# A graph layer and a 16-expert layer on one core: blank rows written behind each expert's last token instead of over every expert's whole slot area

## The chip, the cores and the metric

The kernel runs on one core of one Trainium2 chip. The metric is the device time of one execution in microseconds. All times below come from three timed runs and from one execution taken by the hardware profiler.

## What is computed

There are 6250 nodes with 256 numbers each, 206250 edges sorted by their destination, and 16 experts. The reference, cut to what matters:

```python
def spmm(src, dst, val, h):                      # one hop of the graph
    return segment_sum(val[:, None] * h[src], dst, num_segments=6250)

h = layernorm(x); o = 0
for k in range(2):
    h = spmm(src, dst, edge_weight, h); o = o + h @ W[k]
x = x + o + bias
t = layernorm(x)                                  # the expert layer reads this
top, e = top_k(t @ gate_w + gate_b, 2); p = softmax(top)
moe = sum_k p[k] * (relu(t @ w1[e[k]] + b1[e[k]]) @ w2[e[k]] + b2[e[k]])
y = t + moe
x = x + (y - mean(y)) / sqrt(var(y) + 1e-5) * gamma + beta
```

## The kernel before

The program is written engine by engine, with semaphores between them. Its stages, in order:

**Start.** VectorE sets a tile `zeros` to 0 (L832). ScalarE issues `fill_window` for windows 0 and 1 (L680), waits for both and only then loads `x` (L687). SyncE loads parameters, edges and weights meanwhile. VectorE works out for each edge where its weight belongs in a dense matrix (`dedupe`), and TensorE, ScalarE and VectorE normalise and project the 49 row tiles of `x`.

**The dense matrix.** The 6250 x 6250 adjacency matrix lies in DRAM (`adj`) as 49 windows of 128 rows. A window is first filled with zeros by `fill_window` (3136 KB in runs of 224 numbers), then GpSimd writes its edges with indirect DMAs of 128 elements each (L650), 44 of them for window 0 and 33 for each later one, 1612 in all. GpSimd waits with window c until window c+1 is zero.

**Rows and columns.** TensorE goes through the windows in order (`sum_row`). SyncE waits for all writes of window w and then loads it in 7 pieces of 448 KB into a ring of 8 slots (L559); TensorE multiplies 49 blocks. A block costs one matmul of 512 columns where both hops are summed (w blocks, L1260) and one of 256 columns otherwise (49 - w blocks, L1263). Each matmul is recorded twice. Between two rows TensorE does column jobs (`sum_column`, L1273), whose 256 KB are loaded by SyncE from two windows (L562). How many come behind which row is fixed when the program is built (`plan_columns`). What is left of the columns comes last (`sum_last`, L1286).

**ScalarE's queue meanwhile.** In the order of windows c it issues the loads of the edges of window c (`load_ext`), the zero fill of window c+1, and, from c = 17 on, one `blank_slots` (L475). Each of these copies one expert's blank tile of 128 rows 50 times over the whole slot area of that expert, 6450 KB; a seventeenth blanks the spare tiles. A blank row holds zeros and an address to which the result of an unused row may go. The first numbers of the loop:

```python
if c - LEAD - 1 >= 12 and c - LEAD - 13 <= X:
    act.wait_ge(blank_out, 48)
    blank_slots(act, c - LEAD - 13)
```

**Tokens.** In 25 pairs of tiles the result is normalised and gated, the two chosen experts and the position in each are found, and GpSimd scatters the rows into `slot_in` (L661), at its expert's base plus its rank. Before the first scatter GpSimd waits for all 17 blanks. Between the pieces of the columns SyncE loads `w2` in 8 parts of 1024 KB (L571), the first of them right ahead of the pieces of the second pair.

**Experts.** From the counts VectorE and TensorE work out `step_row`: which 128 slots and which expert each of 113 steps takes. Then SyncE reads four expert numbers and loads four `w1` (L575, L578), waits for the blanks and the scatters, and for each step loads 128 slots `xs` (L592), `b2` (L593) and, from step 4 on, `w1`. TensorE turns `xs` (L1353), multiplies with `w1` (L1362) and `w2` (L1371). `xs` and `b2` of a step count on one semaphore `xs_in`, for which TensorE and VectorE both wait. GpSimd scatters the results to `moe_out`.

**Mix.** The two results of each token are added, normalised and stored.

Of the kernel before, what the change touches and what calls it, by code (L numbers as in the profile page):

```python
# [12 lines left out]
P = 128  # L13
# [22 lines left out]
ZS = 6  # L36
assert COLS * P >= NE and SUB * TWIN <= 1024
# [55 lines left out]
def plan_columns():  # L93
# [4 lines left out]
    for w in range(W):  # L98
# [5 lines left out]
        while w + 1 < W:  # L104
            b = min((level[a] for a in range(whole)), default=whole)
            a = next((a for a in range(whole) if level[a] == b and b < whole), None)
            if a is None or free + 4 * MM > until:
                break
            jobs.append((a, b))
            level[a] += 1  # L110
            free += 4 * MM
        after.append(jobs)
    return after, level
# [9 lines left out]
assert all(2 * max(a, n) >= 4 * W2_Y for a, n in enumerate(LEVEL))  # L123

X = 16
# [42 lines left out]
def column_blocks(a, b):  # L168

    return [(v, [s for s in (2 * b, 2 * b + 1) if v <= s]) for v in windows_of(a)]  # L170


def last_blocks(a):

    return [(v, max(v, 2 * LEVEL[a])) for v in windows_of(a)]
# [7 lines left out]
def build(nc, x, src, dst, edge_weight, gnn_w, gnn_bias, gate_w, gate_b, w1, b1, w2, b2, gamma, beta, out):  # L183
    ctx = ExitStack()
    with ctx:
# [106 lines left out]
        step_row = used[0:1, 2 * P:4 * P].bitcast(I32)  # L292
        idx_tmp = sb("idx_tmp", [P, 3, FIRST], I32)
        spare_at = sb("spare_at", [P, 2, FIRST], I32)

        zeros = sb("zeros", [P, 256])
# [15 lines left out]
        gamma_sb = sb("gamma_sb", [P, D])  # L312
        beta_sb = sb("beta_sb", [P, D])
# [40 lines left out]
        gw_in = sem("gw_in")  # L354
        ends_copied = sem("ends_copied")
# [47 lines left out]
        cumulated = sem("cumulated")  # L403
        steps_found = sem("steps_found")
# [5 lines left out]
        xs_in = sems("xs_in", XR)  # L410
        w1_in = sems("w1_in", 4)
# [49 lines left out]
        def fill_window(eng, w):  # L461
            wait(eng, zeroed[w % ZS], 16 * (w // ZS))
            eng.dma_start(adj_w[w, :, 0:W * P].rearrange("p (a b) -> p a b", b=224),
                          over(zeros[:, :], 0, [[0, W * P // 224], [1, 224]])).then_inc(zeroed[w % ZS], 16)

        def blank_slots(eng, e):

            first, tiles = (e * CAP, CAP // P) if e < X else (X * CAP, SPARE)
            span = P * ROW // 4
            target = slot_in[first:first + tiles * P, :].rearrange("r d -> (r d)").rearrange("(t a k) -> t a k", a=4, k=span)  # L470
            if e < X:
                source = bass.AP(blank.tensor, blank.offset + e * P * ROW, [[0, tiles], [span, 4], [1, span]])
            else:
                source = blank[X * P:FILLS * P, :].rearrange("r d -> (r d)").rearrange("(t a k) -> t a k", a=4, k=span)
            eng.dma_start(target, source).then_inc(slots_blank, 16)  # L475

        def piece_of(v, s0, s1):
            return adj_w[v, :, s0 * P:s1 * P]

# [11 lines left out]
        def _(sp):  # L491
# [13 lines left out]
            for target, row in ((bias_sb, gnn_bias), (gamma_sb, gamma), (beta_sb, beta), (gate_b_sb, gate_b)):  # L505
# [49 lines left out]
            for w in range(W):  # L555
# [4 lines left out]
                for a, b in COLUMNS[w]:  # L560
                    slot, arrived = next_slot()
                    sp.dma_start(slot[:, 0:4 * P].rearrange("p (n k) -> p n k", n=2),  # L562
                                 adj_w[2 * a:2 * a + 2, :, 2 * b * P:(2 * b + 2) * P].rearrange("n p k -> p n k")).then_inc(arrived, 16)
            for i, a in enumerate(ORDER):
# [9 lines left out]
            def expert_of(s):  # L574
                return sp.value_load(step_row[0:1, P + s:P + s + 1], min_val=0, max_val=X - 1)  # L575

            def load_w1(s, e):
                sp.dma_start(w1_r[s % 4], w1[bass.ds(e, 1)].rearrange("e (k p) f -> p (e k) f", p=P)).then_inc(w1_in[s % 4], 16)  # L578
# [8 lines left out]
            for s in range(STEPS):  # L587
                at = sp.value_load(step_row[0:1, s:s + 1], min_val=0, max_val=NSLOT - P)
                e = expert_of(s)
# [3 lines left out]
                sp.dma_start(b2_r[x8], b2[bass.ds(e, 1), :].partition_broadcast(P)).then_inc(xs_in[x8], 16)  # L593
                if s >= 4:
                    sp.wait_ge(up_done, s - 3)
                    load_w1(s, e)
# [17 lines left out]
        def _(pool):  # L614
# [38 lines left out]
            pool.wait_ge(slots_blank, 16 * (X + 1))  # L653
# [18 lines left out]
        def _(act):  # L672
# [6 lines left out]
            for w in range(2):  # L679
                fill_window(act, w)  # L680
# [48 lines left out]
            with act.If(slow):  # L729
# [7 lines left out]
                for e in range(X + 1):  # L737
                    blank_slots(act, e)
            with act.Else():
                for c in range(LEAD + 1, W):  # L740
# [52 lines left out]
            def keep_h(s):  # L793
                e = act.value_load(step_row[0:1, P + s:P + s + 1], min_val=0, max_val=X - 1)
# [6 lines left out]

            act.wait_ge(steps_ready, 1)
            keep_xs(0)
# [21 lines left out]
        def _(dve):  # L825
# [167 lines left out]
            def add_bias(g, row):  # L993
                dve.drain()
# [18 lines left out]
            def keep_column(q, a, last=False):  # L1013
                n = len(windows_of(a))
                dve.drain()
                dve.wait_ge(a_used, pieces(len(last_pieces(a)) if last else 1))
# [3 lines left out]
            dve.wait_ge(params_in, 96)  # L1020
            dve.wait_ge(ln_applied, W)
            q = 0
            for w in range(W):
# [5 lines left out]
                for a, b in COLUMNS[w]:  # L1029
                    keep_column(q, a)  # L1030
# [385 lines left out]
```

## Time and profile before

| what | value |
|---|---|
| three timed runs | 3153.56, 3154.45, 3157.36 us; median 3154.45 |
| profiled execution, its own time | 3153.9 us |
| its span, first to last instruction | 3152.0 us |
| mean granted TensorE clock | 0.946 of full |
| DMA moved | 675.29 MB, mean 214 GB/s |
| start to the first row of the matrix product | 162 us |
| rows and columns up to `sum_last` | 162 to 2250 us |
| tokens | 2250 to 2618 us |
| experts | 2618 to 3056 us |
| mix | to 3152 us |

The span is what the rows of the trace count in; 1.9 us of the execution lie outside it. The median of the runs is 0.55 us above the profiled execution. "Busy" of an engine is the sum of its instructions; a DMA's "landing" is the time from its issue to the moment its semaphore is complete.

### The profile page before, as it was taken

What the parts mean: (1) busy time and instruction counts of PE and PEld (TensorE: products, weight loads), DVE (VectorE), ACT (ScalarE), POOL (GpSimd) and SP (SyncE); (2) the same over time, 40 slices, a digit from 0 to 9 for tenths busy, and PEclk for the clock granted to TensorE, in tenths of its full rate; (3) what the DMA queues carried; (4) which work ended last, traced back from release to release, by engine and by line L of the source; (5) the groups of instructions that cost most, each with busy time, mean ns of one, the idle gap of its engine ahead of it and who ended that gap; (6) DMA issues with size and microseconds to landing.
All of it is one profiled execution on the core that took longest, in us unless ns stands there. A gap on an engine that the chain in (4) does not pass through costs nothing.

```text
span 3152.0 us, 35665 instructions
## 1 busy us (share of the span) xinstructions
PE 2756.7 (87%) x11082; PEld 1936.5 (61%) x11082; DVE 1254.9 (40%) x3060; ACT 363.9 (12%) x950; POOL 1771.7 (56%) x1835
## 2 busy tenths in 40 slices
PE   3996678587887789899999999999889996999985
PEld 1475555364655556566555555444578886999974
DVE  7566433243443424434444433300144333333338
ACT  2600000000000000000000000000034342333330
POOL 4777777777777777777777777730022223332220
PEclk9998888798999899999999999999999997999998
DMA  9796456878888888875666665332355546888865
GB/s 269 150 334 219 150 183 203 291 268 302 313 298 311 289 304 315 298 237 171 184 179 179 184 177 141 83 85 82 130 180 166 169 133 201 247 247 249 249 203 195
DMA packets 490717, 675.29 MB, mean 214 GB/s; under 512 B 91640, under 2 KB 397509, under 8 KB 488098
## 3 DMA queue, kind: packets, MB, share of 16 engines
q1 hardware_dynamic: 230888, 367.72, 38.1%
q10 hardware_dynamic: 197546, 276.62, 25.8%
q0 software_dynamic: 62096, 28.66, 3.6%
q8 instruction: 93, 1.52, 0.2%
q14 instruction: 94, 0.77, 0.1%
HBM read 476.41 MB, written 304.14 MB: 248 GB/s over the span
## 4 chain that ended last, share of the span: by engine, by line
PE 79%; DMA 9%; issue 5%; DVE 3%; DVEq 1%; ACT 1%; ACTq 1%; SPq 0%; POOL 0%; POOLq 0%
PE row L1260 32%; PE row L1263 15%; PE col L1286 8%; DMA room<-adj 8%; PE col L1273 7%; PE row L1362 6%; PE col L1371 6%; PE row L1223 2%; DMA adj<-zeros 1%; PE eq L1353 1%; DVEq L1193 1%; PE row L1315 1%; DVE room L1201 0%; DVE stats L1174 0%; ACTq L687 0%
## 5 line engine op out<-in xcount | busy, mean ns | idle before, releaser
L650 POOL DMA_INDIRECT adj<-tot_all,idx_all x1612 | 1554.3, 964 | 526.4 <-issue 488.1
L1260 PE MATMUL row<-room 128*128 128x512 f32 x2352 | 1038.9, 602 | 136.9 <-issue 136.2
L1260 PEld LDWEIGHTS row<-room 128*128 128x128 f32 x2352 | 454.1, 194 | 695.2 <-issue 692.8
L1263 PE MATMUL row<-room 128*128 128x256 f32 x2450 | 539.7, 380 | 4.8 <-DMA room<-adj 4.8
L1263 PEld LDWEIGHTS row<-room 128*128 128x128 f32 x2450 | 467.5, 191 | 90.1 <-issue 28.5
L1007 DVE TENSOR_TENSOR room<-row,room 128x256 f32<-128x256 f32 x49 | 20.8, 425 | 974.6 <-PE row L1263 974.6
L1273 PE MATMUL col<-room 128*128 128x256 f32 x1190 | 281.3, 396 | 102.7 <-DMA room<-adj 94.0
L661 POOL DMA_INDIRECT slot_in<-room,pos_t x98 | 95.4, 974 | 440.3 <-DVE pos_t L1104 417.5
L1273 PEld LDWEIGHTS col<-room 128*128 128x128 f32 x1190 | 234.0, 199 | 147.4 <-DMA room<-adj 100.5
L667 POOL DMA_INDIRECT moe_out<-room x113 | 120.6, 1067 | 317.9 <-DVE room L1161 313.8
L1286 PE MATMUL col<-room 128*128 128x256 f32 x1260 | 293.7, 392 | 6.3 <-DMA room<-adj 5.5
L1286 PEld LDWEIGHTS col<-room 128*128 128x128 f32 x1260 | 242.8, 196 | 40.0 <-issue 7.0
L1018 DVE TENSOR_TENSOR G<-col,G 128x512 f32<-128x512 f32 (+1 forms) x178 | 122.9, 690 | 349.7 <-PE col L1273 273.6
L754 ACT ACTIVATE tok_small<-tok_small 128x2 f32<-128x2 f32 (+1 forms) x25 | 5.1, 203 | 2105.1 <-DVE tok_small L1045 2104.9
L1362 PEld LDWEIGHTS row<-room 128*128 128x128 f32 x1808 | 219.6, 193 | 9.9 <-ACT room L791 2.5
L1362 PE MATMUL row<-room 128*128 128x128 f32 x1808 | 222.0, 276 | 1.9 <-ACT room L791 1.9
L1371 PE MATMUL col<-room 128*128 x904 | 213.9, 379 | 0.0
L1371 PEld LDWEIGHTS col<-room 128*128 128x128 f32 x904 | 162.9, 190 | 17.8 <-issue 0.3
L1161 DVE SCALAR_TENSOR_TENSOR room<-col,room 128x256 f32<-128x256 f32 x113 | 54.7, 484 | 268.5 <-PE col L1371 268.5
L798 ACT ACTIVATE room<-row,b_sb 128x128 f32<-128x128 f32 x452 | 129.4, 368 | 264.3 <-PE row L1362 264.3
L897 DVE TENSOR_TENSOR eq<-mine,key 128x1020 f32<-128x1020 f32 (+1 forms) x99 | 117.2, 1184 | 9.3 <-issue 1.2
L899 DVE TENSOR_TENSOR eq<-eq,ext 128x1020 f32<-128x1020 f32 (+1 forms) x99 | 117.2, 1184 | 8.4 <-issue 1.3
(174 smaller groups left out, 1614.4 us busy)
## 6 DMA issues: line engine op xcount, KB each, us to landing
room<-adj SPq DMA_DIRECT2D x422, 448.0 KB, 4.9
adj<-zeros ACTq DMA_DIRECT2D x45, 3136.0 KB, 19.3
slot_in<-blank ACTq DMA_DIRECT2D x16, 6450.0 KB
room<-in_L_ffn_w SPq DMA_DIRECT2D x113, 512.0 KB, 4.4
room<-adj SPq DMA_DIRECT2D x155, 256.0 KB, 6.4
adj<-tot_all,idx_all POOLq DMA_INDIRECT x1612
room<-slot_in SPq DMA_DIRECT2D x113, 129.0 KB, 2.7
room<-in_L_ffn_b SPq DMA_DIRECT2D x113, 128.0 KB, 4.0
```

The source lines that it names most:

```text
L650: pool.indirect_dma_start(adj[:, :], bass.IndirectOffsetOnAxis(ap=idx_all[:, col:col + 1], axis=0), tot_all[:, col:col + 1], None).then_in ...
L667: pool.indirect_dma_start(moe_out[:, :], bass.IndirectOffsetOnAxis(ap=xs[s % XR][:, D:D + 1].bitcast(I32), axis=0), ys[u], None).then_inc( ...
L798: last = act.activation(hT[s % 2][:, c, :], row_bank[s % 2][:, c * P:(c + 1) * P], ACT.Relu, bias=b1_sb[:, bass.ds(e * FH + c, 1)])
L897: dve.tensor_tensor(same, mine, over(key[:, :], TWIN + j + 1, [[1, m], [1, TWIN]]), ALU.is_equal)
L899: dve.tensor_tensor(same, same, over(weights, TWIN + j + 1, [[1, m], [1, TWIN]]), ALU.mult)
L1018: return dve.tensor_tensor(g_pair, col_bank[q % CB][:, 0:n * D].rearrange("p (n d) -> p n d", d=D), g_pair, ALU.add).then_inc(col_kept, 1)
L1260: last = pe.matmul(row_bank[w % 2][:, :].rearrange("p (h d) -> p h d", h=2), block_, yz(s), start=(s == 0), stop=(s == W - 1))
L1263: last = pe.matmul(row_bank[w % 2][:, D:2 * D], block_, yz(s)[:, 1, :], start=(s == 0), stop=(s == W - 1))
L1273: last = pe.matmul(col_bank[q % CB][:, n * D:(n + 1) * D], slot[:, at:at + P], yz(s)[:, 0, :], start=(s == blocks[0]), stop=(s == blocks[-1]))
L1286: last = pe.matmul(col_bank[q % CB][:, n * D:(n + 1) * D], slot[:, (s - s0) * P:(s - s0 + 1) * P], yz(s)[:, 0, :], start=(s == first[v]), ...
L1362: last = pe.matmul(row_bank[s % 2][:, c * P:(c + 1) * P], w1_r[s % 4][:, k, c * P:(c + 1) * P], xsT[s % 2][:, k, :], start=(k == 0), stop= ...
L1371: last = pe.matmul(col_bank[s % 2][:, 0:D], hT[s % 2][:, c, :], w2_sb[:, bass.ds(e * FH + c, 1), :], start=(c == 0), stop=(c == FH - 1))
```

## The change

- **Blanks.** `blank_slots` is gone. The spare tiles are blanked once by ScalarE at window 12 (`blank_spare`). For each of the 16 experts `blank_tail` writes one blank tile of 128 rows, 129 KB, starting at the first slot behind its last token. The address comes from the counts: TensorE sums them into one row, VectorE adds the expert's base (`fill_row`), and the issuing engine reads it with a value load. SyncE writes those of experts 0 to 7, ScalarE those of 8 to 15, after the counts are known (`tails_known`) and before the first step. SyncE waits for all 17 before it loads the first slots; GpSimd no longer waits for any.
- **Long runs.** `zeros` grows from 256 to 896 numbers per partition, and the fills of windows 0 and 1 are made in runs of 896 numbers instead of 224. All other fills keep 224.
- **First w1.** The first four `w1` loads and their value loads move from SyncE to ScalarE, behind its blanks.
- **gamma and beta** move into the space of `tot_all` and are loaded by SyncE in the token stage, ahead of the first `w2`, instead of at the start; VectorE waits for them ahead of its use of beta.
- **Semaphores.** `b2` gets semaphores of its own; TensorE waits for `xs` alone.
- The column jobs carry their first and last block instead of a pair number; the jobs themselves are the same.

```diff
+ZEROS = 7 * P
-        def fill_window(eng, w):
+        def fill_window(eng, w, run=224):
...
-        def blank_slots(eng, e):
-            first, tiles = (e * CAP, CAP // P) if e < X else (X * CAP, SPARE)
...
+        def blank_spare(eng):
+            eng.dma_start(slot_in[X * CAP:NSLOT, :], blank[X * P:FILLS * P, :]).then_inc(slots_blank, 16)
+
+        def blank_tail(eng, e):
+            at = eng.value_load(fill_row[0:1, e:e + 1], min_val=e * CAP, max_val=e * CAP + CAP - P)
+            eng.dma_start(slot_in[bass.ds(at, P), :], blank[e * P:(e + 1) * P, :]).then_inc(slots_blank, 16)
...
# SyncE
                 if i == 0:
                     sp.wait_ge(a_used, W * (W // PIECE) + sum(len(jobs) for jobs in COLUMNS))
+                    for target, row in ((gamma_sb, gamma), (beta_sb, beta)):
+                        sp.dma_start(target, as_row(row).partition_broadcast(P)).then_inc(affine_in, 16)
...
             sp.wait_ge(a_used, take())
+            sp.wait_ge(tails_known, 1)
+            for e in range(X // 2):
+                blank_tail(sp, e)
             sp.wait_ge(steps_ready, 1)
-            for s in range(4):
-                load_w1(s, expert_of(s))
             sp.wait_ge(slots_blank, 16 * (X + 1))
...
# GpSimd
-            pool.wait_ge(slots_blank, 16 * (X + 1))
...
# ScalarE
-                fill_window(act, w)
+                fill_window(act, w, ZEROS)
...
-                    if c - LEAD - 1 >= 12 and c - LEAD - 13 <= X:
+                    if c == LEAD + 8:
                         act.wait_ge(blank_out, 48)
-                        blank_slots(act, c - LEAD - 13)
+                        blank_spare(act)
...
+            act.wait_ge(tails_known, 1)
+            for e in range(X // 2, X):
+                blank_tail(act, e)
             act.wait_ge(steps_ready, 1)
+            for s in range(4):
+                load_w1(act, s, expert_of(act, s))
...
# VectorE
             dve.wait_ge(counted, 2)
+            dve.tensor_tensor(fill_row, row_bank[1][0:1, 3 * P:3 * P + X], slot_base[0:1, :], ALU.add)
+            dve.drain()
+            dve.memset(done[:], 0.0).then_inc(tails_known, 1)
...
# TensorE
             pe.wait_ge(counted, 1)
+            pe.matmul(row_bank[1][0:1, 3 * P:3 * P + X], ones[:, 0:1], routed[PAIRS % 2][:, 0, :], start=True, stop=True)
```

## Rows read from the trace of the kernel before

**Rows 1.** The page: busy time of each engine.

```profile
PE 2756.7 (87%) x11082; PEld 1936.5 (61%) x11082; DVE 1254.9 (40%) x3060; ACT 363.9 (12%) x950; POOL 1771.7 (56%) x1835
```

**Rows 2.** Stretches: PE, PEld, DVE, ACT, POOL busy; clock; DMA share; GB/s.

```profile
300.00:560.00 260.00, 179.84 (x678) 132.86 (x678) 106.69 (x177) 0.00 (x0) 197.78 (x204) 0.85 0.55 181
600.00:1300.00 700.00, 577.51 (x2028) 395.17 (x2028) 268.17 (x457) 0.00 (x0) 531.09 (x555) 0.91 0.85 298
1350.00:1600.00 250.00, 248.17 (x830) 157.13 (x829) 107.95 (x184) 0.00 (x0) 188.21 (x197) 1.00 0.65 193
```

**Rows 3.** Waits from 600 to 1300 us: total, times, longest.

```profile
PE col L1273 <- DMA room<-adj: 94.0, 11, 15.8
```

**Rows 4.** The blanks' line: duration min/median/max in ns, first and last issue.

```profile
L475 ACTq DMA_DIRECT2D slot_in<-blank x17: 7576/35887/49700, 534.3 to 1309.9; - x17
```

**Rows 5.** GpSimd's edge writes alone, counted from the start (x is the number issued).

```profile
0.00:306.40 306.40, 207.44 (x209) 0.95 0.85 242
0.00:725.40 725.40, 526.04 (x539) 0.90 0.74 230
0.00:808.80 808.80, 589.26 (x605) 0.89 0.76 239
0.00:1142.40 1142.40, 842.36 (x869) 0.90 0.79 258
```

**Rows 6.** SyncE's queue: issue of the pieces of window 15.

```profile
743.51 3.50 SPq L559 DMA_DIRECT2D room<-adj  x7
```

**Rows 7.** The chain that ended last: start, length, what.

```profile
311.15 6.80 PE row L1260 x10
...
1220.96 21.46 PE row L1260 x50
...
1243.74 31.52 DMA room<-adj
```

**Rows 8.** Three stretches: row 28; the columns before row 28; those before row 26.

```profile
1382.40:1415.70 33.30, 33.30 (x100) 18.75 (x99) 15.05 (x27) 0.00 (x0) 25.12 (x27) 1.00 0.68 210
1357.50:1381.80 24.30, 24.13 (x111) 21.20 (x112) 9.46 (x16) 0.00 (x0) 18.50 (x20) 1.00 0.73 218
1252.60:1291.90 39.30, 23.91 (x103) 20.42 (x103) 9.06 (x14) 0.00 (x0) 29.84 (x32) 0.83 0.85 290
```

**Rows 9.** Timeline of the start: VectorE's first finished columns, GpSimd's first edge write.

```profile
25.68 0.17 DVE L908 COPY_PREDICATED idx_all<-twin_of,spare_at 128x6 int32<-128x6 int32 x1
...
35.30 1.14 POOL L650 DMA_INDIRECT adj<-tot_all,idx_all  x1 [33.22 <-DMA adj<-zeros]
```

**Rows 10.** DMA queues from 5 to 30 us: packets, MB, share of 16 engines.

```profile
q10 hardware_dynamic: 6987, 6.57, 77.7%
q1 hardware_dynamic: 5253, 1.74, 29.9%
```

**Rows 11.** SyncE's DMA queue from 300 to 550 us, which loads pieces.

```profile
q1 hardware_dynamic: 9312, 22.42, 25.1%
```

**Rows 12.** The chain where the token stage begins.

```profile
2249.62 0.38 SPq L571
2250.05 6.33 DMA room<-adj
```

**Rows 13.** The chain where the expert stage begins.

```profile
2617.75 0.50 SPq L575
...
2622.82 0.27 SPq L588
...
2624.62 3.90 DMA room<-in_L_ffn_b
```

**Rows 14.** The timeline where VectorE takes up the counts.

```profile
2612.99 0.27 DVE L1121 TENSOR_SCALAR tot_all<-row 16x128 f32<-16x128 f32 x1
```

**Rows 15.** The page's DMA issues: KB each, median us to landing.

```profile
room<-in_L_ffn_w SPq DMA_DIRECT2D x113, 512.0 KB, 4.4
...
room<-slot_in SPq DMA_DIRECT2D x113, 129.0 KB, 2.7
```

More of the change, by code:

```diff
@@ L108, in plan_columns @@
                 break
-            jobs.append((a, b))
+            jobs.append((a, 2 * b, 2 * b + 2))
             level[a] += 1
@@ L112, in plan_columns @@
         after.append(jobs)
-    return after, level
+    return after, [2 * b for b in level]
 COLUMNS, LEVEL = plan_columns()
@@ L122 @@
 W2_Y = 8
-assert all(2 * max(a, n) >= 4 * W2_Y for a, n in enumerate(LEVEL))
+assert all(max(2 * a, n) >= 4 * W2_Y for a, n in enumerate(LEVEL))
 X = 16
@@ L165, in tok_shape, with column_blocks @@
     return (LASTR if v[-1] == W - 1 else P), len(v)
-def column_blocks(a, b):
-    return [(v, [s for s in (2 * b, 2 * b + 1) if v <= s]) for v in windows_of(a)]
+def column_blocks(a, s0, s1):
+    return [(v, range(max(s0, v), s1)) for v in windows_of(a)]
 def last_blocks(a):
-    return [(v, max(v, 2 * LEVEL[a])) for v in windows_of(a)]
+    return [(v, max(v, LEVEL[a])) for v in windows_of(a)]
 def last_pieces(a):
@@ L459, in load_ext, with expert_of, load_w1 @@
                     eng.dma_start(target, view).then_inc(ext_in[c % 3], 16)
-        def fill_window(eng, w):
+        def fill_window(eng, w, run=224):
             wait(eng, zeroed[w % ZS], 16 * (w // ZS))
-            eng.dma_start(adj_w[w, :, 0:W * P].rearrange("p (a b) -> p a b", b=224),
-                          over(zeros[:, :], 0, [[0, W * P // 224], [1, 224]])).then_inc(zeroed[w % ZS], 16)
-        def blank_slots(eng, e):
-            first, tiles = (e * CAP, CAP // P) if e < X else (X * CAP, SPARE)
[L469 to L475, printed above, removed]
+            eng.dma_start(adj_w[w, :, 0:W * P].rearrange("p (a b) -> p a b", b=run),
+                          over(zeros[:, :], 0, [[0, W * P // run], [1, run]])).then_inc(zeroed[w % ZS], 16)
+        def blank_spare(eng):
[3 more added lines that the diff above has]
+            eng.dma_start(slot_in[bass.ds(at, P), :], blank[e * P:(e + 1) * P, :]).then_inc(slots_blank, 16)
         def piece_of(v, s0, s1):
             return adj_w[v, :, s0 * P:s1 * P]
+        def expert_of(eng, s):
+            return eng.value_load(step_row[0:1, P + s:P + s + 1], min_val=0, max_val=X - 1)
+        def load_w1(eng, s, e):
+            eng.dma_start(w1_r[s % 4], w1[bass.ds(e, 1)].rearrange("e (k p) f -> p (e k) f", p=P)).then_inc(w1_in[s % 4], 16)
         def ring_count():
@@ L504, in _ @@
             sp.dma_start(gate_w_sb[:], gate_w.rearrange("(k p) e -> p k e", p=P)).then_inc(params_in, 16)
-            for target, row in ((bias_sb, gnn_bias), (gamma_sb, gamma), (beta_sb, beta), (gate_b_sb, gate_b)):
+            for target, row in ((bias_sb, gnn_bias), (gate_b_sb, gate_b)):
                 sp.dma_start(target[:], as_row(row).partition_broadcast(P)).then_inc(params_in, 16)
@@ L736, in _ @@
                 act.wait_ge(blank_out, 48)
-                for e in range(X + 1):
-                    blank_slots(act, e)
+                blank_spare(act)
             with act.Else():
@@ L993, in add_bias @@
             def add_bias(g, row):
+                if row is beta_sb:
+                    dve.wait_ge(affine_in, 32)
                 dve.drain()
@@ L1028, in _ @@
                 keep_row(w)
-                for a, b in COLUMNS[w]:
-                    keep_column(q, a)
+                for a, s0, s1 in COLUMNS[w]:
+                    keep_column(q, a, sum(len(blocks) > 0 for v, blocks in column_blocks(a, s0, s1)), 1)
                     q += 1
@@ L1294, in _ @@
                 sum_row(w)
-                for a, b in COLUMNS[w]:
-                    sum_column(q, a, b)
+                for a, s0, s1 in COLUMNS[w]:
+                    sum_column(q, a, s0, s1)
                     q += 1
```

55 lines of the change are left out of this document (28 added, 27 removed).

## The prediction

> **What bounds the kernel now.** I read the page first, then stretches by stage, the waits of two stretches, the chain that ended last, and at last the places that the change touches. The page says that TensorE is busy 87% of the span and that GpSimd is busy 56%: neither is full over the whole span [rows 1]. The stretches say where the gaps are: from 300 to 560 us TensorE works 180 of 260 us, from 600 to 1300 us 578 of 700, and from 1350 on 248 of 250 [rows 2]. So there are three regimes. Time that is lost before 1350 us is lost for good, because nothing later has slack; the end follows from when the rows get past 1350 us.
>
> In the first regime TensorE waits for GpSimd. GpSimd has issued the 209 writes of windows 0 to 5 by 306.4 us [rows 5], and TensorE starts row 5 at 311.15 [rows 7]: 4.8 us with SyncE's load between them, call it 5. In the second regime it is another wait: of TensorE's 122 idle us, 94.0 stand before 11 column jobs whose loads have not landed [rows 3]. DMA is at 0.85 share there, against 0.55 before and 0.65 behind [rows 2]. It is the stretch in which ScalarE issues its 17 blanks, 534 to 1310 us [rows 4]: 16 x 6450 KB = 106 MB written, of 675 MB in all. The load on the chain at 1243.74 takes 31.5 us to land [rows 7]. The clearest pair is the columns before row 26 (102 matmul records in 39.3 us, clock 0.83) and those before row 28, behind the last blank (110 records in 24.3 us, clock 1.00) [rows 8]: same kind of work, one with and one without the blanks beside it. The blanks delay GpSimd's signal as well: window 15's writes are issued by 725.4 us, SyncE issues its pieces only at 743.51 [rows 5, 6]: 18.1 us for a part of the way that took 4.8 in all at window 5.
>
> **The big term: no blanks beside the rows.** Without them a row starts at the later of "GpSimd done + 5" and "TensorE free". GpSimd's own pace is not in question: 264 writes from 808.8 to 1142.4 us [rows 5] are 1.264 us each, 41.7 us a window. For TensorE I use full clock: row 28 takes 33.3 us for 77 block units, 0.432 each, so row w takes (49 + w) x 0.432; a column record takes 24.3 / 110 = 0.22 us [rows 8]. A unit here is one block of one row, two records.
>
> GpSimd binds up to about window 25. It is ready at 1142.4 + 5 = 1147.4. Can TensorE be there? Window 17 is ready at 808.8 + 5 = 813.8; rows 17 to 24 are 556 units, 240 us, the columns between them 328 records (70, 78, 86, 94 by the plan), 72 us: 1126. Counted from window 23 (2 x 41.7 earlier, 1064.0) it is 145 units and 94 records, 83.3 us: 1147.3. That is a tie, so a slower clock behind small waits would show; I take 1 us off. From there GpSimd is ahead: window 27 is ready at 1230.8, TensorE gets to it at 1147.4 + 149 x 0.432 + 102 x 0.22 = 1234, and two windows later it is 10 us behind, for good. So: row 25 starts at 1147.4 instead of 1220.96 [rows 7], 73.6 us earlier, and the columns before row 26 take 22.4 instead of 39.3 us [rows 8], 16.9. Together 90.5, less 1 for the clock: **-89.5 us**. All later work is the same and stays without gaps.
>
> **The first fills.** GpSimd's first write comes at 35.30, released by the zero fill, and its first columns have been ready since 25.85 [rows 9]; the start of GpSimd shifts all of the above one to one, so 0 to 9.4 us can be had. In 5 to 30 us the two queues fill all engines. ScalarE's pays 25 x 16 x 0.777 / 6.57 = 47.3 us per MB of DMA engine time [rows 10]; SyncE's, with long packets, 250 x 16 x 0.251 / 22.42 = 44.8 [rows 11]. On 6.42 MB over 16 engines that is 1.0 us. Without gamma and beta 0.26 MB go, 0.8 us. The larger part is who goes first: SyncE's packets take 29.9% of 25 us, 7.5 us [rows 10], and packets four times as long on the other side let the fills have more of the engines. Lower bound 1 us, upper bound 9.4; I take 6, over half of the 7.5 and the two small terms: **-6 us**. The longer memset of `zeros` is hidden: ScalarE is still issuing earlier loads. The loads of SyncE that come later instead are edges and parameters that VectorE, busy without a pause there, needs later. A rule of the Trainium skill speaks against this part ("DMA: Bandwidth & Descriptors", section Specifications): a transfer runs at line rate from 512 B on, which runs of 224 numbers (896 B) satisfy already; by it longer runs give nothing, and the sum would be 3067.5. The rows do not quite agree, 47.3 against 44.8 us per MB, but that is a small difference and from mixed packets.
>
> **gamma and beta.** They stand in SyncE's queue ahead of the first `w2`, behind which the pieces come that TensorE waits for [rows 12]. Two more issues of 0.43 us (0.38 and a gap, [rows 12]) and 0.26 MB at 44.8 us per MB over 16 engines, 0.7: **+1.6 us**. Bounds 0 and 3.
>
> **The start of the experts.** Now the blanks are on the path. VectorE takes up the counts at 2612.99 [rows 14]; one more small operation (0.27 us, the one in that row) and a signal put the start of the tails at about 2613.4, and the steps behind them 0.4 later, which hides behind the tails. One value load and one DMA on SyncE: four took 2617.75 to 2622.82, 1.27 us each [rows 13]. Eight: 10.2 us, to 2623.6, on both engines at once. Landing 2.7 us (the slot load of the same 129 KB, [rows 15]): 2626.3. Before, two value loads and the `xs` load lay between 2622.82 and the `b2` issue at 2624.62 [rows 13]; `xs` is issued one issue, 0.5, ahead of that, so 1.3 us after the waits: 2627.6, and lands 2.7 later at 2630.3. Before, TensorE was released at 2624.62 + 3.90 = 2628.5 by `b2` [rows 13], for which it no longer waits. **+1.8 us**. Behind SyncE's waits stand `xs` and `b2` of all steps. Behind ScalarE's tails stand four `w1`, the first issued at 2623.6 + 1.3 and landed 4.4 later [rows 15], 2629.3, ahead of the first turned tile, and then its own copy of that tile: its issues last until 2623.6 + 4 x 1.27 = 2628.7, also ahead. The bounds: 1.0 us a tail and a landing of 2.0 give -1; 1.6 a tail and 5 landing give +7. No row shows a copy inside DRAM of this size; the nearest is the slot load.
>
> **Hidden or nothing.** GpSimd's dropped wait had been fulfilled since 1340 us. The extra matmul is beside VectorE's own work. The steps themselves are matmul without gaps.
>
> **Sum.** -89.5 - 6 + 1.6 + 1.8 = -92.1. The profiled execution took 3153.9, so 3061.8 for it; the median stood 0.55 higher: **3062.3 us**.
>
> **Rivals.**
> - *Half of the contention stays* (0.15). Zero fills, edges and pieces go on, and DMA share without blanks is still 0.55 to 0.65. If half of each column wait stays (some 8.5 us before rows 18, 20, 22, 24), 34 us less the 21 of room counted from window 17 shift row 25 by 13, and 8.5 stay before row 26: 3062 + 22 = 3084. Against it: 110 records without a gap at a DMA share of 0.73 [rows 8].
> - *The long runs give nothing* (0.15): the fills are bound by their bytes, 6.42 MB at the same rate, and SyncE's packets keep their turns. Then only the 0.8 of gamma and beta is left of the 6: 3067.5. For it: the two costs per MB differ by 5% only [rows 10, 11]. The 512 B rule above says the same.
> - *The tails cost more* (0.1): ScalarE's and SyncE's copies collide, or each lands in 5 us and takes 1.6 to issue: the upper bound of +7 instead of +1.8, 3067.5.
> - *More comes off* (0.06): the start shifts by 9 and the tails hide: 3055.
> - *Slower* (0.02): the column waits are the columns' own, from their short strided runs and the slots of the ring, and the blanks merely stand beside them. Then the rows gain nothing, the start is swallowed by the same waits, and gamma, beta and the tails at their upper bounds cost 3 + 6: 3163. It needs over 6.3 us of cost to be slower at all. The columns before row 28 [rows 8] speak against it.
> - The forecast itself: 0.52.
>
> A difference of 0.2%, 6 us, is about what a measurement of this kernel can tell from none. Only the slower rival and some mixture of it with "same" fall outside faster: 0.96 faster, 0.02 same, 0.02 slower. The range takes in half of the contention above. Below, the lower bounds of all terms (9.4 at the start, gamma and beta 0, tails -1, no loss of clock) give 3053.6; GpSimd also needed 271 us for its first 209 writes [rows 5, 9] where its pace makes 264, and these 7 may go too: 3046 to 3086.
>
> **What would show it.** The line of the blanks gone and total DMA near 572 MB. GpSimd's first write at about 29 us. No column wait on `adj` loads between 600 and 1300 us; instead waits of rows for GpSimd, 5 to 15 us every second row, dying out near window 25, at about 1140. `sum_last` starts near 2156 instead of 2250, the first `xs` turn about 95 less than now plus 3. The prediction is wrong if the waits before columns remain, if GpSimd's pace of 1.264 us changes with the DMA load, or if the sequence from counts to the first turn takes over 20 us.

## The result and the profile after

Four runs stand on each side. Before: 3153.56 to 3157.36 us, median 3154.84. After: 3075.42 to 3079.67 us, median **3077.61**. The ratio is 0.9754, 95% interval 0.9737 to 0.9771: 77.2 us faster. The forecast was 3062.3, 92.1 us faster, with a range of 3046 to 3086. Direction and range hold; 15 us of the gain did not come.

The page of the kernel after, profiled at 3076.55 us with a span of 3074.7 (engines, DMA totals, DMA issues with the median landing last):

```profile
PE 2756.6 (90%) x11084; PEld 1935.1 (63%) x11084; DVE 1252.5 (41%) x3062; ACT 363.2 (12%) x950; POOL 1769.5 (58%) x1835
...
DMA packets 483295, 571.74 MB, mean 186 GB/s; under 512 B 91737, under 2 KB 390438, under 8 KB 482819
...
adj<-zeros ACTq DMA_DIRECT2D x45, 3136.0 KB, 15.4
...
room<-adj SPq DMA_DIRECT2D x155, 256.0 KB, 3.1
room<-slot_in SPq DMA_DIRECT2D x113, 129.0 KB, 3.6
```

TensorE is busy for the same 2757 us as in [rows 1]: nothing was saved in work, only in gaps. The traffic fell from 675 to 571.7 MB, as foretold.

Stretches of the kernel after (PE, PEld, DVE, ACT, POOL busy; clock; DMA share; GB/s). The first two answer to [rows 2]; the next three are rows 17, 19 and 23 of the matrix; the last is the end of GpSimd's window 23:

```profile
300.00:560.00 260.00, 184.50 (x682) 134.93 (x683) 109.35 (x180) 0.00 (x0) 197.50 (x206) 0.85 0.57 182
600.00:1300.00 700.00, 638.12 (x2240) 429.70 (x2239) 299.61 (x504) 0.00 (x0) 531.04 (x555) 0.95 0.61 187
...
806.50:837.40 30.90, 30.76 (x98) 19.30 (x98) 5.31 (x8) 0.00 (x0) 23.31 (x25) 0.93 0.79 251
890.00:922.60 32.60, 32.49 (x98) 19.57 (x98) 7.55 (x10) 0.00 (x0) 24.67 (x27) 0.91 0.75 235
1061.80:1095.60 33.80, 33.59 (x98) 19.48 (x98) 10.28 (x14) 0.00 (x0) 25.57 (x28) 0.93 0.73 228
1045.00:1058.00 13.00, 11.86 (x55) 10.07 (x53) 1.03 (x4) 0.00 (x0) 9.95 (x11) 1.00 0.90 255
```

From 600 to 1300 us TensorE has 638 us of work instead of 578, and DMA is at 0.61 instead of 0.85. Its waits in that stretch (total, times, longest):

```profile
PE row L1274 <- issue: 57.0, 7, 14.5
...
PE col L1287 <- DVE room L1018: 4.9, 8, 0.6
```

No column waits for a load any more, where 94.0 us stood [rows 3]. What is left is seven waits of rows. The view names no releaser for them ("issue"). That they are waits for GpSimd's writes and SyncE's load behind them is read from the times: the six longest end 3.5 to 3.9 us after SyncE issues that window's pieces, and what SyncE had waited for is named:

```profile
SPq L568 <- DMA adj<-tot_all,idx_all: 31.7, 1, 31.7
```

That is SyncE's wait in the stretch from 1050 to 1060 us; it ends when GpSimd's writes of window 23 have landed. GpSimd's edge writes alone, counted from the start, to the end of windows 23 and 25:

```profile
0.00:1051.80 1051.80, 777.00 (x803) 0.92 0.66 201
0.00:1135.20 1135.20, 840.28 (x869) 0.93 0.66 199
```

The timeline: GpSimd's first write; then, at window 19 and again at window 23, ScalarE's fill of a later window and SyncE's issue of this window's pieces:

```profile
30.23 1.14 POOL L656 DMA_INDIRECT adj<-tot_all,idx_all  x1 [28.14 <-DMA adj<-zeros]
...
870.59 0.45 ACTq L468 DMA_DIRECT2D adj<-zeros  x1
...
886.27 3.49 SPq L568 DMA_DIRECT2D room<-adj  x7
...
1044.40 0.45 ACTq L468 DMA_DIRECT2D adj<-zeros  x1
...
1058.11 3.49 SPq L568 DMA_DIRECT2D room<-adj  x7
```

From the same timeline, for six odd windows of this one execution, all in us. The third column says how long before the end of the last write the last fill was issued, the fourth how long behind it SyncE issues the pieces:

| window | last write ends | last fill, before that | pieces, behind that |
|---|---|---|---|
| 5 | 300.0 | 23.0 | 1.2 |
| 17 | 801.8 | 16.2 | 1.2 |
| 19 | 885.1 | 14.5 | 1.2 |
| 21 | 968.5 | 10.6 | 3.2 |
| 23 | 1051.8 | 7.4 | 6.3 |
| 25 | 1135.2 | 1.0 | 5.1 |

The odd windows between 5 and 17 are like these two, 1.2 us.

The chain that ended last: row 25 and the columns before row 26, the end of row 48, and the start of the experts:

```profile
1148.08 21.68 PE row L1274 x50
...
1180.73 22.25 PE col L1287 x102
...
2160.00 0.45 PE row L1277 x2
...
2161.80 8.30 DMA room<-adj
...
2170.23 9.83 PE col L1300 x31
...
2527.71 0.29 SPq L477
...
2537.45 4.61 DMA slot_in<-blank
...
2543.40 5.37 DMA room<-slot_in
2548.91 0.68 PE eq L1368 x2
...
2555.42 3.46 PE row L1377 x16
```

These rows split the 77.3 us of span (3152.0 to 3074.7) by stage:

| stage | forecast | measured |
|---|---|---|
| GpSimd's first write, 35.30 to 30.23 | -6 | -5.1 |
| end of row 48 on top of it, 2249.6 to 2160.5 | -89.5 | -84.0 |
| columns behind row 48, gamma and beta in front | +1.6 | +3.5 |
| counts to the first turned tile | +1.8 | +5.9 |
| first product of step 1 at a mean granted clock of 0.57 instead of 1.00 | 0 | +1.4 |
| the rest, unassigned | 0 | +1.0 |

The end of row 48 before is where the chain leaves it, at the first issue of [rows 12]. The table is from one execution on each side, and its small rows are within what executions differ by. The end, behind the last store of the experts, took 94.8 to 99.4 us in twelve traces whose code for it is the same. From the end of row 48 to the counts it took 362.0 to 365.7 us in eight traces of kernels with gamma and beta at the same place; the kernel after has the highest of these, and before has 362.3, so the +3.5 of the third row may be anything from 0 to 3.5. The +1.4 stands in some of the traces only: that product takes 2.05 us in three kernels with the same four `w1` ahead of it (experiments 2, 6 and the first of 8) and 3.5 to 3.8 in others. Why is open.

### The profile page after: what moved, and what is told of

The parts are those of the page before. It is cut to its first block, busy times and chain, and to the rows that moved or that the text cites. A ratio compares the mean times of both kernels' runs of the same rounds, so it can differ in the third digit from the quotient of the medians.

```text
span 3074.7 us, 35870 instructions
## 1 busy us (share of the span) xinstructions
PE 2756.6 (90%) x11084; PEld 1935.1 (63%) x11084; DVE 1252.5 (41%) x3062; ACT 363.2 (12%) x950; POOL 1769.5 (58%) x1835
## 4 chain that ended last, share of the span: by engine, by line
PE 86%; issue 6%; DVE 4%; DVEq 2%; DMA 1%; ACT 1%; SPq 0%; ACTq 0%; POOL 0%; POOLq 0%
PE row L1274 34%; PE row L1277 17%; PE col L1287 8%; PE col L1300 8%; PE row L1377 7%; PE col L1386 6%; PE row L1237 2%; PE eq L1368 1%; PE row L1329 1%; DVEq L1207 1%; DVE room L1215 0%; DVE stats L1188 0%; DMA room<-adj 0%; DVE room L1018 0%; DMA base_row<-in_dst 0%
## 5 line engine op out<-in xcount | busy, mean ns | idle before, releaser
L1274 PE MATMUL row<-room 128*128 128x512 f32 x2352 | 1051.9, 608 | 148.6 <-issue 148.0
L1300 PE MATMUL col<-room 128*128 128x256 f32 x1260 | 294.0, 392 | 9.1 <-DMA room<-adj 8.4
L1287 PE MATMUL col<-room 128*128 128x256 f32 x1190 | 262.8, 380 | 8.5 <-DVE room L1018 8.5
L1300 PEld LDWEIGHTS col<-room 128*128 128x128 f32 x1260 | 243.1, 196 | 42.9 <-issue 9.9
L1287 PEld LDWEIGHTS col<-room 128*128 128x128 f32 x1190 | 224.9, 190 | 43.8 <-issue 13.7
L1386 PEld LDWEIGHTS col<-room 128*128 128x128 f32 x904 | 162.9, 190 | 17.7 <-issue 0.2
## 6 DMA issues: line engine op xcount, KB each, us to landing
adj<-zeros ACTq DMA_DIRECT2D x45, 3136.0 KB, 15.4
```

The source lines that it names most:

```text
L1274: last = pe.matmul(row_bank[w % 2][:, :].rearrange("p (h d) -> p h d", h=2), block_, yz(s), start=(s == 0), stop=(s == W - 1))
L1287: last = pe.matmul(col_bank[q % CB][:, n * D:(n + 1) * D], slot[:, at:at + P], yz(s)[:, 0, :], start=(s == blocks[0]), stop=(s == blocks[-1]))
L1300: last = pe.matmul(col_bank[q % CB][:, n * D:(n + 1) * D], slot[:, (s - s0) * P:(s - s0 + 1) * P], yz(s)[:, 0, :], start=(s == first[v]), ...
L1386: last = pe.matmul(col_bank[s % 2][:, 0:D], hT[s % 2][:, c, :], w2_sb[:, bass.ds(e * FH + c, 1), :], start=(c == 0), stop=(c == FH - 1))
```

## Experiments

**1. The blanks' traffic back, and nothing else.** ScalarE copies 16 x 6450 KB to a tensor that nobody reads, where the blanks used to stand. Two forms: the same long runs as before (33 KB), and rows of 1032 B.

```diff
+beside = dram("beside", (X * CAP, ROW))          # second form: ROW + 2, written in rows of ROW
...
+                    if 0 <= c - LEAD - 13 < X:
+                        copy_beside(act, c - LEAD - 13)
```

> The changed kernel plus the sixteen copies of 6450 KB each of the kernel before, at the same places of ScalarE's queue and in the same shape, but into a DRAM tensor that nobody reads. Theory 1 (traffic beside the rows): the column waits on adj loads come back, some 90 us of them between 600 and 1300 us, row 25 starts near 1220 less the 5 us of the earlier start, and the time is 3077.6 + 84 = about 3160 us. Rival (the gain came from elsewhere, such as GpSimd's dropped wait or the split semaphores): 3078 to 3085 us and no column waits.

Measured: 3158.52 us (3156.24 to 3167.47, 8 runs), ratio to before 1.0018 (1.0007 to 1.0028). The stretch of 600 to 1300 us, its waits, and its DMA (queue: packets, MB, share of 16 engines; issues with the median landing):

```profile
600.00:1300.00 700.00, 581.88 (x2027) 395.55 (x2026) 272.62 (x462) 0.00 (x0) 531.31 (x554) 0.91 0.85 298
```

```profile
PE col L1298 <- DMA room<-adj: 87.6, 14, 14.8
```

```profile
q10 hardware_dynamic: 58669, 139.88, 53.8%
...
room<-adj SPq DMA_DIRECT2D x71, 256.0 KB, 23.6
```

By its time this kernel is the same as before (0.2% above). It is the kernel before again, nearly number for number: 582 us busy against 578, DMA share 0.85, 87.6 us of column waits against 94.0 [rows 2, 3]. A column's 256 KB land in 23.6 us instead of 3.1. All of the gain of the rows is the traffic of the blanks. The tails and the moved loads are still in this kernel: its 3.6 us above before is about what they cost, less the earlier start.

> As the run before it, but the same bytes go in rows of 1032 bytes (destination rows 8 bytes apart) instead of long pieces. Theory 1a (what hurts is the DMA engines' time, bytes for bytes): at least as slow as the run with long pieces, 3160 us or more, since short packets cost more engine time per byte. Theory 1b (what hurts is how long one packet holds an engine before the other queue has its turn): the loads of pieces and columns land in under 15 us instead of 30, the columns hardly wait, and the time is 3085 to 3115 us.

Measured: 3415.05 us (3412.0 and 3418.1), ratio 1.0822 (1.08 to 1.0844). The same three views:

```profile
600.00:1300.00 700.00, 472.90 (x1661) 326.56 (x1661) 221.07 (x375) 0.00 (x0) 458.83 (x480) 0.83 0.87 218
```

```profile
DVE low L902 <- DMA ext<-in_edge_weight: 294.1, 7, 48.5
...
POOL adj L664 <- DMA adj<-zeros: 96.2, 4, 33.8
```

```profile
q10 hardware_dynamic: 101368, 97.47, 57.5%
...
room<-adj SPq DMA_DIRECT2D x57, 256.0 KB, 9.3
```

The same bytes cost 257 us more in short rows. Theory 1a's "3160 or more" covers this without having foreseen it; of theory 1b the landing holds and the time doesn't. The landing of columns did get shorter, 9.3 us, and no column waits for DMA: beside short packets SyncE's loads get through. But ScalarE's own queue now holds VectorE 294 us for edges and GpSimd 96 us for fills, because they stand in order behind the copies: three issues of the first edge load behind a copy, from 697 us on, hold ScalarE for 57 to 69 us each, where with long runs they take 0.3 to 0.7. A MB of ScalarE's queue, fills and edge loads included, costs 0.575 x 16 x 700 / 97.47 = 66 us of engine time, against 0.538 x 16 x 700 / 139.88 = 43 with long runs. So the form of the copies decides who waits, and the amount is not a matter of bytes alone.

**2. The first two fills in short runs.**

```diff
-                fill_window(act, w, ZEROS)
+                fill_window(act, w)
```

> The changed kernel with the first two zero fills in runs of 224 numbers again. Theory (the long runs bring the fills forward): GpSimd's first edge write comes at 34.5 us (35.3 less the 0.8 for gamma and beta) instead of 30.2, all rows come 4.3 us later, the time is about 3082 us. Rival (bytes only, both lengths run at line rate): the first write stays at 30 to 31 us and the time at 3078 us.

Measured: 3081.96 us (3081.52 to 3082.63), ratio 0.9767 (0.975 to 0.9783), 4.4 us above after. The timeline of GpSimd's first write:

```profile
34.85 1.14 POOL L656 DMA_INDIRECT adj<-tot_all,idx_all  x1 [32.77 <-DMA adj<-zeros]
```

It comes 4.6 us later than in the kernel after, and the time follows it one to one. Only 35.30 - 34.85 = 0.45 us is left for gamma and beta, which no longer lie beside the fills; in ten traces with the same long first fills the first write comes at 30.17 to 30.67, so 0.45 is no more than executions differ by. The two queues from 5 to 25 us (packets, MB, share of 16 engines), ScalarE's and SyncE's, first in the kernel after and then in this one:

```profile
q10 hardware_dynamic: 1887, 6.38, 80.2%
q1 hardware_dynamic: 2611, 1.33, 22.6%
```

```profile
q10 hardware_dynamic: 5162, 4.93, 72.7%
q1 hardware_dynamic: 4387, 1.48, 29.4%
```

A MB of ScalarE's queue costs 20 x 16 x 0.802 / 6.38 = 40.2 us of engine time with long runs and 20 x 16 x 0.727 / 4.93 = 47.2 with short ones. On 6.42 MB over 16 engines that is 2.8 us. SyncE's share also falls, from 29.4% to 22.6% of 20 us, 1.4 us. The 512 B rule that the forecast weighed ("DMA: Bandwidth & Descriptors", Specifications, in the Trainium skill) gives the wrong time here: it makes runs of 896 B and of 3584 B alike, and the first write comes at 34.85 against 30.23 us.

**3. gamma and beta later.** Their two loads move from ahead of the first `w2` (pair 0) to pair 8.

> The changed kernel with the loads of gamma and beta moved behind the eighth pair of tiles, when all of w2 is issued. Theory (they delay the pieces of the second pair): from the end of row 48 to the first long column sum it takes 6.9 us as before instead of 9.7, and the rest follows: 2.9 us less, 3074.8 us. Rival (the pieces wait for something else): 9.7 us stay, 3077.6 us.

Measured: 3076.49 us (3072.18 to 3077.88), ratio 0.9745 (0.9729 to 0.9761). The chain:

```profile
2163.83 0.45 PE row L1278 x2
...
2164.72 6.26 DMA room<-adj
```

The landing on the chain is 6.26 us again, near the 6.33 of [rows 12], instead of 8.30; from the end of row 48 to the long run of columns it is 6.8 us instead of 9.8. But the 9.8 of the kernel after is a high one: in the traces of the seven kernels of experiments 1 (long runs), 2, 4, 5, 7 and 8 (both), which load gamma and beta at the same place, this takes 8.6 to 9.0 us. So the two loads cost about 2 us, and 2.9 only in the one trace that the expectation was made from. In the time, 1.1 us lower, neither is told from the scatter.

**4. Two w1 first instead of four.** ScalarE loads `w1` of steps 0 and 1; SyncE those of steps 2 and 3, behind the slots of steps 1 and 2.

> The changed kernel, but ScalarE loads only the first two w1 ahead of the steps, SyncE the third and fourth behind the slots of steps 1 and 2. Theory (the four w1, 2 MB, are on the DMA engines when the first slots are loaded): the first slot load lands in 3 to 4 us instead of 5.4, the first turn comes about 2 us earlier after its issue. Rival (the slot load is slow by itself behind the tails): 5.4 us stay. Time 3075.6 or 3077.6 us; the profile decides.

Measured: 3074.87 us (3073.03 to 3077.2), ratio 0.9745 (0.9728 to 0.9761). The chain:

```profile
2536.03 5.16 DMA slot_in<-blank
...
2542.54 2.17 DMA room<-slot_in
```

The first slots land in 2.17 us instead of 5.37. This is clear of what executions differ by: with four `w1` ahead they land in 4.1 to 5.4 us in nine traces, with two in 2.17 here and in 2.12 in the kernel of experiment 9. The four `w1`, 2 MB, had been on the DMA engines at the same moment. The last tail still lands only after 5.16 us; this experiment doesn't touch it. The time is 2.7 us lower, which its scatter does not tell from none.

**5. No idle clock.** TensorE fills its waits before rows 4 to 23 with products of the identity and zeros into a bank that the row overwrites.

```diff
+                for _ in range(idle_mm.get(w, 0)):
+                    pe.matmul(row_bank[w % 2][:, :], ident[:], zeros[:, 0:512], start=True, stop=True)
```

> The changed kernel with 5 to 16 extra matmuls (identity times zeros, 0.86 us each, into the row's bank ahead of its first real one) where TensorE waits for a window's writes, in rows 4 to 23; they fill the waits but for some 2 us. Theory (the waits cost clock as well as themselves): rows 17 to 23 run at clock 1.00 instead of 0.91 to 0.93 and take 28 to 31 us instead of 31 to 34, row 25 starts 3 to 8 us earlier, 3070 to 3075 us. Rival (those rows are slow because their pieces land late): clock up, rows as long as before, 3077 us or more.

Measured: 3076.17 us (3070.14 to 3079.42), ratio 0.9741 (0.9724 to 0.9757), not told from the kernel after. Rows 17, 19, 23 and 25, and SyncE's issue of the pieces of window 25:

```profile
807.90:838.20 30.30, 30.21 (x98) 19.11 (x98) 2.33 (x3) 0.00 (x0) 22.98 (x25) 0.94 0.79 257
891.50:921.10 29.60, 29.43 (x98) 18.54 (x98) 7.48 (x9) 0.00 (x0) 22.43 (x24) 1.00 0.83 262
1062.20:1093.50 31.30, 31.15 (x98) 18.54 (x98) 10.63 (x13) 0.00 (x0) 23.68 (x26) 1.00 0.77 246
1148.60:1182.40 33.80, 33.65 (x98) 19.11 (x98) 12.57 (x15) 0.00 (x0) 25.58 (x28) 0.95 0.72 227
...
1142.87 4.72 SPq L568 DMA_DIRECT2D room<-adj  x7
```

Rows 19 and 23 take 29.6 and 31.3 us at full clock instead of 32.6 and 33.8 at 0.91 and 0.93. A clock that is lost behind short waits is real, 2 to 3 us a row. But row 25 gains nothing from it: TensorE is done with row 24 at 1146.1 and then waits until 1148.75 for window 25's own pieces, which SyncE issued 5.5 us behind GpSimd's last write (1137.4). Row 25 now has the lower clock itself, and row 48 ends 1025.4 us behind that write, where it was 1025.3 in the kernel after.

**6. Columns in the gaps.** The plan of column jobs may place a job one block wide, and also behind even rows, before which TensorE waits: 256 jobs instead of 153.

```diff
-        until = POOL_T0 + POOL_US * (chunk_at(w + 2) if w + 2 < W else COLS) + LANDING + LATE
+        due = POOL_T0 + POOL_US * (chunk_at(w + 2) if w + 2 < W else COLS) + LANDING
+        until = due + (LATE if w % 2 else 10.0)
...
+            s1 = min(level[a] + 2, w + 1)
+            if free + 2 * (s1 - level[a]) * MM > until:
+                break
+            jobs.append((a, level[a], s1))
```

> The changed kernel with column jobs behind even rows too, one block wide where only one is ready, so that the waits for GpSimd are filled with columns that otherwise come later. Theory (TensorE waits for GpSimd up to window 25, and the end follows from what is left to do then): about 23 more column blocks are done before row 25, row 48 ends 10 to 13 us earlier, 3065 to 3068 us. Rival (GpSimd's pace decides alone, or 100 more jobs cost VectorE and SyncE as much): 3075 us or more.

Measured: 3064.72 us (3061.78 to 3066.97), ratio 0.9708 (0.9692 to 0.9724): 12.9 us below after, and the intervals do not meet.

```profile
600.00:1300.00 700.00, 651.41 (x2258) 433.75 (x2259) 359.02 (x588) 0.00 (x0) 531.53 (x554) 0.97 0.61 190
```

TensorE works 651 of the 700 us instead of 638. The expectation had the gain mostly at the wrong place. Row 48 ends at 2163.3, not earlier than in the trace of the kernel after; GpSimd finished window 25 at 1141.8 in this execution instead of 1135.2, and counted from there row 48 ends 3.8 us earlier, not 10 to 13. What shrinks more are the columns behind it, because more of them were done in the waits: 339.3 us, where it is 347.9 in the kernel after and 344.2 to 347.9 in eight traces with the old plan.

**7. All fills in long runs.** `run=224` becomes `run=ZEROS` for every window.

> The changed kernel with all 49 zero fills in runs of 896 numbers. Theory (in rows 21, 23 and 25 GpSimd's signal is late by 3 to 5 us because a zero fill holds the DMA engines, and long runs take less engine time): fills land earlier, less engine share, the signal of window 23 comes up to 2 us after the last write instead of 6, up to 5 us less, 3073 to 3076 us. Rival (longer packets hold an engine longer against the small writes): the signal comes later, 3078 to 3085 us.

Measured: 3072.92 us (3070.4 to 3075.61), ratio 0.9737 (0.972 to 0.9753). DMA issues:

```profile
adj<-zeros ACTq DMA_DIRECT2D x45, 3136.0 KB, 11.6
```

A fill lands in 11.6 instead of 15.4 us. From 600 to 1300 us ScalarE's queue moves the same 55.14 MB in 21.6% of the engines' time instead of 26.9%: 43.9 us of engine time per MB instead of 54.6. The signal of window 23 is still 4.5 us late, and row 25 starts 10.0 us behind GpSimd's last write (1138.7) instead of 12.9; row 48 ends 3.1 us nearer to it. The shorter fill helps a little and is not the whole of it.

**8. Fills out of the way.** From window 12 on the fill waits until TensorE has taken the pieces of an earlier row, so that it does not lie on the last writes of an odd window. In the second form the products of experiment 5 are added.

```diff
                     if c + 1 < W:
+                        r = c - 6
+                        if r >= 6:
+                            act.wait_ge(a_used, (r + 1) * (W // PIECE) + sum(len(jobs) for jobs in COLUMNS[:r]))
                         fill_window(act, c + 1)
```

> The changed kernel, but from window 12 on ScalarE issues the zero fill of window c+1 only when TensorE has finished row c-6, so that it no longer lies on GpSimd's last writes of windows 21, 23 and 25. Theory (the fill delays the signal, the signal delays the rows): the pieces of window 23 are issued 1.3 us after GpSimd's last write instead of 6, those of window 25 too instead of 5, row 25 starts 3 to 7 us nearer to GpSimd's end of window 25 than 13.2 us, 3071 to 3075 us. Rival (only the slower clock behind waits counts): the signal comes early, but row 25 starts as late as before, 3077 us or more.

Measured: 3071.99 us (3066.81 to 3073.94), ratio 0.9735 (0.9722 to 0.9748). GpSimd to the end of window 25, SyncE's pieces of windows 23 and 25 in the timeline, and the chain at row 25:

```profile
0.00:1138.60 1138.60, 843.35 (x869) 0.93 0.63 196
```

```profile
1057.17 3.29 SPq L568 DMA_DIRECT2D room<-adj  x7
...
1139.96 3.41 SPq L568 DMA_DIRECT2D room<-adj  x7
```

```profile
1144.45 21.46 PE row L1277 x50
```

The last write of window 23 ends at 1055.4, that of window 25 at 1138.76. SyncE issues window 23's pieces 1.8 us behind the former instead of 6.3, and window 25's 1.2 us behind the latter. Row 25 starts 1144.45 - 1138.76 = 5.7 us behind GpSimd instead of 1148.08 - 1135.20 = 12.9. Row 48 ends 2156.6 - 1138.8 = 1017.8 us behind the same point, instead of 2160.5 - 1135.2 = 1025.3. Part of this is clock: TensorE no longer waits before row 23, and row 23 takes 31.2 us at full clock instead of 33.8.

In this trace GpSimd is 3.6 us later at window 25 than in that of the kernel after. Such a difference need not come of the edit: the kernels after and of experiments 3 and 4 are the same up to row 48, and their traces have the end of window 25 at 1135.2, 1139.0 and 1136.8. But row 48 ends 1025.3 us behind it in all three. So distances from GpSimd can be compared between these traces, and places in time only to about 4 us. The edit also moves fills onto the last writes of other windows: those of windows 9, 10, 11, 15 and 19, with a fill issued 1.7 to 2.1 us before their end, are now signalled 5.4 us late instead of 1.2.

> The run before it together with the extra matmuls that keep the clock up. Theory (signal and clock together make up what the prediction missed in the rows): row 25 starts about 5 to 6 us behind GpSimd's end of window 25 instead of 13.2, as the prediction had it, 3069 to 3072 us. Rival (something else holds the rows): it stays above 9 us, 3074 us or more.

Measured: 3069.87 us (3068.8 to 3071.91), ratio 0.973 (0.9717 to 0.9743). The time is in its range, the distance is not: row 25 starts 8.0 us behind GpSimd, because the added products, sized for the old waits, hold row 23 for some 3 us once the wait is gone.

**9. What paid, together.** Experiments 3, 4, 6 and 7 in one kernel.

> The changed kernel with four of the edits at once: column jobs behind even rows, all zero fills in long runs, gamma and beta behind the eighth pair, only two w1 ahead of the first slots. Theory (each works at its own place, so they add up): 3064.7 - 2.9 - 2.3 - 3.3 = 3056 us, 3053 to 3059. Rival (they share one slack): 3061 us or more.

Measured: **3058.35 us** (3056.32 to 3060.68), ratio 0.9694 (0.9681 to 0.9707): 19.3 us below the kernel after and 96.8 below before (9 runs of it, median 3155.13). It is within 3053 to 3059. The four edits alone were 12.9, 4.7, 2.7 and 1.1 us below after, 21.4 in all; of these only the first is clear of its scatter by itself.

## Why the prediction was right, and where its sizes were off

*The mechanism* of the big term held as it stood. With the blanks' traffic back, experiment 1, the waits and the time come back; with it gone, no column waits for a load. The columns before row 26 take 22.3 us, forecast 22.4. The rival "slower" is out. The rival "half of the contention stays" did not happen in the form priced: it put the leftover in front of the columns, and there it is 0.

*Row 25, forecast 1141.4 with the earlier start, measured 1148.08.* This is the largest miss, 6.4 us by the end of row 48. The start has no part in it: GpSimd's end of window 25, forecast at 1142.4 - 6 = 1136.4, came at 1135.2. The step that failed is "a row starts at GpSimd done + 5", with "1 us for the clock". Row 25 itself does not wait, it starts where row 24 ends. Row 23 is the late one. It starts 1061.96 - 1051.8 = 10.2 us behind GpSimd's last write instead of 5, and from its start to that of row 25 it takes 86.1 us instead of the 83.3 of the forecast. So 5.2 and 2.8 us were missing, less the 1.2 that GpSimd was early.

The 5.2 is the late signal. The 5 came from window 5 of the kernel before, where the DMA share from 296 to 306 us is 0.02. At window 23 a zero fill of 3136 KB, issued at 1044.40, lies on GpSimd's last writes (DMA share 0.90 from 1045 to 1058), and SyncE issues the pieces 6.3 us behind them. The table of six windows shows the same in one trace: 1.2 us where the last fill was issued 14.5 us or more before the last write ended, and 3.2 to 6.3 where it was 10.6 us or less. The 2.8 is nearly all clock: rows 17, 19 and 23 take 30.9, 32.6 and 33.8 us at a mean granted clock of 0.91 to 0.93, where full clock gives 28.5, 29.4 and 31.1. In row 19 the clock is 0.50 (1.2 GHz) from 890 to 896 us, after TensorE had done nothing for 7 us, and 1.00 (2.4 GHz) from 898 on.

Experiment 5 takes the clock away alone and gains nothing by row 48. Experiment 8 moves the fill, and with the wait the clock of row 23 comes back as well, so it does not part the two; row 48 ends 7.5 us nearer to GpSimd. So the late signal is what has to go first. What it is worth in time is less sharp: 5.6 us between medians whose intervals overlap. The trace of before had shown a delay at the same place, 18.1 us at window 15; the forecast gave all of it to the blanks, but the fills, which stayed, are enough for 5 to 6 us.

*The long runs, forecast -6, measured -5.1*, of which experiment 2 gives 4.6. The rival that they give nothing is out. The size was nearly right and its parts were not: the forecast gave 1.0 us to the cost per MB (47.3 against 44.8) and most of the rest to turns, and of the 4.6 the cost is 2.8 (47.2 against 40.2) and SyncE's smaller share 1.4. The 44.8 was SyncE's, whose packets had 2.4 KB on average, and was no bound for runs of 3584 B.

*gamma and beta, forecast +1.6 with a bound of 3, measured +2.9 in the trace of after*, 9.8 against 6.9 us from the end of row 48 to the long run of columns. By the seven other traces, 8.6 to 9.0, it is +1.7 to +2.1, and there the forecast was about right. What made the landing 8.30 in the one trace, where it is 7.1 to 7.5 in the seven, is not known.

*The tails, forecast +1.8 with an upper bound of 7, measured +5.9.* The issues were right: about 1.24 us a tail, the first at 2527.71. The landing, taken from a slot load as 2.7 [rows 15], was 4.61; the first slots then took 5.37 instead of 2.7. The last tail takes 4.2 to 5.3 us in all eleven traces that have it at this place, never 2.7. For the slots, experiment 4 shows the cause, the four `w1` that ScalarE issues at that time. The forecast had counted when the first of them lands and not what it and its three neighbours do to others. For the tail, no run tells whether it is ScalarE's eight copies beside it or the copy inside DRAM itself; that stays open. The rival "the tails cost more" was nearer the truth here than the forecast: its collision is real, its 1.6 us an issue is not. From counts to first turn it is 2527.3 to 2548.9, 21.6 us, past the 20 that the forecast had named as a sign of error.

*Together:* 6.4 less by the end of row 48, 1.9 more at the columns, 4.1 more at the tails, and 2.4 in the last two rows of the table make the 14.8 between -92.1 and -77.3. The first has its cause above, the third in part; the 1.9 and the 2.4 are no larger than what executions differ by.

One sentence of the forecast is wrong and harmless: a unit is not "one block of one row, two records". Row 28 has 49 blocks and 98 records but 77 units, since each of the 28 blocks with a matmul of 512 columns counts as two; the sums are done with 77.

## What to carry to other kernels

Copies that nobody waits for are not free: price them by what their packets do to the small loads that an engine does wait for, and look whether those are the ones that stand on the chain. A delay measured where DMA is quiet (here 5 us from last write to first product) must not be carried to a stretch where a large transfer still lies on the same moment. The place of an event in one trace can move between executions of the same code, here by 4 us; compare its distance from the engine that sets the pace, which stayed within 0.1 us. When several transfers are moved to one point, count each one's bytes against its neighbours' landing, not only its own landing against its user.

## What the runs showed of the hardware

- Short and long packets share the DMA engines unevenly: beside copies in 33 KB runs a load of 256 KB lands in 23.6 us, beside the same copies in 1032 B rows in 9.3, without them in 3.1. The copies' own queue pays for it, 66 instead of 43 us of engine time per MB, and with the copies all that stands behind them in it.
- Zero fills of 3136 KB land in 15.4 us in runs of 896 B and in 11.6 in runs of 3584 B. Their queue costs 54.6 and 43.9 us of engine time per MB (600 to 1300 us, experiment 7).
- In the odd windows of the kernel after SyncE goes on 1.2 us behind the end of GpSimd's last small indirect write when the last 3136 KB fill was issued 14.5 us or more before it, and 3.2 to 6.3 us behind when it was issued 1.0 to 10.6 us before.
- A load of 129 KB lands in 4.1 to 5.4 us beside four loads of 512 KB and in 2.1 to 2.2 beside two.
- Behind waits of 5 to 10 us rows 17, 19 and 23 run at a mean granted clock of 0.91 to 0.93 and take 2 to 3 us longer than at 1.00.
